# Block copies of the transposed history: sixteen on one issuing engine, or ten and six on two

### Which function is being tuned?

```python
qe = jnp.broadcast_to(query[:, None, :], history.shape)
act_in = jnp.concatenate([qe, history, qe - history, qe * history], axis=-1)
h = prelu(act_in @ W1.T + b1, a1)
h = prelu(h @ W2.T + b2, a2)
scores = jnp.where(mask, (h @ W3.T + b3)[..., 0], neg_inf)
interest = jnp.einsum('bs,bsd->bd', jax.nn.softmax(scores), history)
q, k, v = ...            # four heads of 64, from query, history, history
p = jax.nn.softmax(jnp.where(mask, q @ k / 8, neg_inf))
mha = (p @ v).reshape(B, D) @ out_w.T + out_b
z = jnp.concatenate([interest, mha], axis=-1) @ Wo.T + bo
y = prelu(layernorm(z) * ln_w + ln_b, ao)
```

### Which lines change?

SyncE issues ten of the sixteen copies of each set and GpSimd the other six, each part behind the same two waits as before. The six have semaphores of their own, and whoever waits for the copies of a set waits for both. GpSimd's program is a loop over the steps now: it issues the copies of set n + 2, and takes the root and stores the output of a block at the steps where VectorE has them.

```diff
+    FROM_SP, FROM_ACT = 10, 10
...
+        shuffled_p = [sem(f"shuffled_p{k}") for k in range(3)]
...
         def wait_shuffled(engine, n):
 
-            engine.wait_ge(shuffled[n % 3], 16 * K * K * (n // 3 + 1))
+            engine.wait_ge(shuffled[n % 3], 16 * FROM_ACT * (n // 3 + 1))
+            engine.wait_ge(shuffled_p[n % 3], 16 * (K * K - FROM_ACT) * (n // 3 + 1))
+
+        def shuffle(engine, n, first, last, landed):
+
+            engine.wait_ge(flipped, J * (n + 1))
+            at_least(engine, layer2, n - 2)
+            for x in range(first, last):
+                i, j = x % K, x // K
+                engine.dma_start(hT[j * T:(j + 1) * T, n % 3, i, :, :, :, :].rearrange("p c j g t -> p (c j g t)"),
+                                 flip[i * T:(i + 1) * T, n % 2, j, :]).then_inc(landed[n % 3], 16)
...
-            def shuffle(n):
-
-                sp.wait_ge(flipped, J * (n + 1))
-                at_least(sp, layer2, n - 2)
-                for j in range(K):
-                    for i in range(K):
-                        sp.dma_start(hT[j * T:(j + 1) * T, n % 3, i, :, :, :, :].rearrange("p c j g t -> p (c j g t)"),
-                                     flip[i * T:(i + 1) * T, n % 2, j, :]).then_inc(shuffled[n % 3], 16)
-
...
             for n in range(3, NS):
-                shuffle(n)
+                shuffle(sp, n, 0, FROM_SP, shuffled)
                 if n + RING - 3 < NS:
                     load(n + RING - 3)
...
-            for t in range(NB + 1):
+            def root(t):
                 side = slice(0, (BLOCKS[t][1] - BLOCKS[t][0]) * GB if t < NB else R_LAST)
                 pool.wait_ge(z_moments, 2 * t + 2)
                 pool.tensor_tensor(rstd[side, 1:2], rstd[side, 0:1], minus_half[side, :], ALU.pow).then_inc(z_rstd, 1)
-                if t < NB:
-                    pool.wait_ge(y_ready, t + 1)
-                    pool.dma_start(out[BLOCKS[t][0] * GB:BLOCKS[t][1] * GB, :], y[side, :]).then_inc(stored, 16)
+
+            for n in range(-2, NS + 1):
+                if n + 2 < NS:
+                    shuffle(pool, n + 2, FROM_ACT, K * K, shuffled_p)
+                for t in range(NB):
+                    if n == BLOCKS[t][1] + 2:
+                        root(t)
+                    if n == min(BLOCKS[t][1] + 3, NS):
+                        pool.wait_ge(y_ready, t + 1)
+                        pool.dma_start(out[BLOCKS[t][0] * GB:BLOCKS[t][1] * GB, :],
+                                       y[0:(BLOCKS[t][1] - BLOCKS[t][0]) * GB, :]).then_inc(stored, 16)
+            root(NB)
```

More of the change, by code:

```diff
@@ L240, in _ @@
             load(1)
-            shuffle(0)
+            shuffle(sp, 0, 0, FROM_SP, shuffled)
             load(2)
-            shuffle(1)
+            shuffle(sp, 1, 0, FROM_SP, shuffled)
             load(3)
-            shuffle(2)
+            shuffle(sp, 2, 0, FROM_SP, shuffled)
             load_weight(outw_n[:, :, :], out_w, ld_late)
```

### What does the profiler show before the change?

The page is one execution under the profiler, slowest core; times in us unless marked ns, Lnnn a source line. Parts: engine busy times, 40 slices in busy tenths (PEclk is TensorE's granted clock), DMA queues, the critical chain, the costliest instruction groups (busy, mean ns, idle before and its releaser), DMA issues.

```text
span 347.5 us, 5501 instructions
## 1 busy us (share of the span) xinstructions
PE 259.3 (75%) x1956; PEld 114.5 (33%) x1956; DVE 210.2 (60%) x350; ACT 111.7 (32%) x417; POOL 14.5 (4%) x40
## 2 busy tenths in 40 slices
PE   6759837498684887884797498575884995779984
PEld 6413212243231334331233253231332442324442
DVE  2886652753872684776557656873684677663732
ACT  3343221323440442343143323431441343123240
POOL 8100000000000000000000000000000000000100
PEclk9988869699699699896889899898797896998999
DMA  8857879746864776578577846865777587443000
GB/s 221 279 131 182 214 243 286 211 116 156 216 189 121 193 196 187 121 219 218 140 153 210 215 118 176 232 200 133 183 198 195 104 216 164 113 105 88 2 9 8
DMA packets 37743, 57.88 MB, mean 167 GB/s; under 512 B 8999, under 2 KB 11135, under 8 KB 37717
## 3 DMA queue, kind: packets, MB, share of 16 engines
q1 hardware_dynamic: 35727, 56.29, 61.3%
q0 software_dynamic: 272, 0.84, 0.8%
q10 hardware_dynamic: 1718, 0.41, 0.6%
HBM read 29.72 MB, written 0.52 MB: 87 GB/s over the span
## 4 chain that ended last, share of the span: by engine, by line
SPq 47%; PE 27%; DMA 9%; DVE 9%; issue 7%; POOLq 0%; ACT 0%; POOL 0%; DVEq 0%
SPq L232 44%; PE psum L316 23%; DMA hT<-flip 7%; DVE qhT L727 4%; DMA hist<-in_history_dram 2%; DVE h L742 2%; SPq L219 2%; PE psum L407 2%; DVE h L735 2%; PE psum L382 1%; SPq L224 1%; DVE flip L718 1%; DVE query_n L880 0%; DVE w_n L886 0%; DVE w_n L884 0%
## 5 line engine op out<-in xcount | busy, mean ns | idle before, releaser
L727 DVE TENSOR_TENSOR qhT<-hT,qn 128x1024 f32<-128x1024 f32 x52 | 63.4, 1222 | 98.8 <-DMA hT<-flip 98.8
L316 PE MATMUL psum<-h,w2T 64*64 64x250 f32 (+1 forms) x208 | 22.2, 507 | 71.2 <-DVE h L742 71.2
L316 PE MATMUL psum<-hT,w1T 128*64 128x512 f32 x208 | 66.4, 772 | 2.5 <-DMA hT<-flip 2.5
L718 DVE STREAM_TRANSPOSE flip<-hist 128x1024 f32<-128x1024 f32 x52 | 61.5, 1220 | 11.1 <-DMA hist<-in_history_dram 8.2
L316 PE MATMUL psum<-qhT,w1T 128*64 128x512 f32 x208 | 50.3, 605 | 0.0
L639 ACT ACTIVATE log_p<-log_t,small 128x250 f32<-128x250 f32 (+1 forms) x26 | 13.0, 501 | 101.6 <-DVE small L752 101.5
L624 ACT COPY qn<-qT 128x200 f32<-128x200 f32 (+1 forms) x205 | 43.2, 306 | 6.1 <-DVE qhT L727 6.0
L651 ACT ACTIVATE pooled<-psum,small 128x256 f32<-128x256 f32 x26 | 12.3, 474 | 77.5 <-PE psum L316 77.5
L316 PEld LDWEIGHTS psum<-h,w2T 64*64 64x64 f32 x208 | 6.5, 161 | 78.9 <-DVE h L742 77.4
L316 PE MATMUL psum<-hist,p_w 125*32 125x256 f32 (+1 forms) x416 | 27.8, 385 | 0.5 <-ACT p_w L645 0.5
L316 PE MATMUL psum<-hT,kq 128*32 128x256 f32 x416 | 27.3, 379 | 0.0
(11 more groups left out here) (138 smaller groups left out, 220.6 us busy)
## 6 DMA issues: line engine op xcount, KB each, us to landing
hT<-flip SPq DMA_DIRECT2D x416, 64.0 KB, 2.9
hist<-in_history_dram SPq DMA_DIRECT2D x25, 1024.0 KB, 6.6
hist<-in_history_dram SPq DMA_DIRECT2D x1, 600.0 KB, 5.8
query_n<-in_query_dram SPq DMA_DIRECT2D x2, 256.0 KB, 4.1
woT<-in_wo_t_dram SPq DMA_DIRECT2D x1, 512.0 KB, 4.2
rows_b<-in_rows_dram POOLq DMA_DIRECT2D x1, 384.0 KB, 7.3
out_dram<-w_n POOLq DMA_DIRECT2D x3, 120.0 KB, 2.5
w_n<-in_w_t_dram ACTq DMA_DIRECT2D x1, 256.0 KB, 5.4
```

The source lines that it names most:

```text
L316: return pe.matmul(o, l, r, start=first, stop=last, skip_group_check=True)
L718: dve.transpose(view(flip, (n % 2) * K * SLOTS + j * G * T, [(J * G * T, C), (SLOTS, K), (1, G * T)]), view(hist, (n % RING) * G * J * D + ...
L727: dve.tensor_tensor(view(qhT, (n % 2) * K * SLOTS + c * J * G * T, dims), view(hT, (n % 3) * K * SLOTS + c * J * G * T, dims), view(qn, (( ...
```

### What were the times without the change?

| | |
|---|---|
| time, median of three | 352.5 us |
| profiled execution, its own time | 349.52 us |
| its span in the trace | 347.5 us |
| busy: PE, DVE, ACT, POOL | 259.3, 210.2, 111.7, 14.5 us |
| mean granted clock of TensorE | 0.881 |
| DMA engines busy with the hardware queue of SyncE (q1) | 61.3% |
| chain that ended last, SyncE's queue at the copies (L232) | 44% of the span |
| the same chain, matmuls at L316 | 23% |
| copies `hT<-flip`: number, size, issue to landing | 416, 64 KB, 2.9 us |
| VectorE at L727 (`times_query`), idle before it for these copies | 98.8 us in 26 waits |
| TensorE's second layer, idle before it for VectorE | 71.2 us |

### Did it help?

The changed kernel takes 313.25 us (median of four runs, 310.63 to 316.49), the kernel before 352.37 us beside it. The ratio is 0.88, with a 95% interval of 0.8733 to 0.8866.

The account below looks back on a forecast made before the run. The prediction took SyncE's issuing to bound the steps, at 11.85 us each. Six fewer issues (3.8 us per two steps), 1 us from the clock and 0.5 us later landing gave 9.8 us, 48 us less: 304 us, range 292 to 322.

Parts of the forecast that it names:

- The main cause: In the steps, SyncE's issuing is the bound: sixteen copies take 10.7 to 11.0 us, 0.63 to 0.69 us each.
- the path over two steps: From one history load's release through sixteen copies, landing, VectorE and TensorE to the next such release: 23.7 us, falling to 19.9.
- GpSimd's price: GpSimd's issuing of the six copies: 0.58 to 0.73 us each, about 4 us a step, beside SyncE's 6.4.
- The way to a slower kernel: GpSimd's issues above 1.8 us each; at 2.1 us, 12.6 us a step and about 370 us; chance of slower 0.08.
- the landing: Copies land a little later, perhaps 0.5 us, as the DMA engines go from 61.3% to some 75% busy.
- the clock: Shorter idle times keep TensorE's clock higher, taking 1 us off VectorE's and TensorE's 10.8 us after landing.
- The sum: All terms together: 9.8 us a step, 2.0 us less over some 24 steady steps, 48 us.
- Outside the steps: The kernel's start and end, which were expected to change little.

### Why was the prediction right, and which terms were off?

The forecast was 304 us, in a range of 292 to 322 us; the measured time is 313.25 us, against 352.37 us.

**The main cause.** The kernel before was held by the rate at which one engine issues transfers. SyncE issued sixteen block copies and one history load a set, 0.64 us each, some 10.8 of the 11.84 us of a step (load to load, over 18 steps). The change takes six issues away from it, and with that the time falls to 0.88 of what it was. With those six put back on SyncE, and everything else of the change kept, the kernel took 350.35 us (1.0025 of the kernel before); with three moved in place of six it took 327.5 us. The prediction gave 0.63 to 0.69 us an issue from two sets of sixteen that took 10.7 to 11.0 us; these two give 0.67 to 0.69 us, and the lower end belongs to other sets, which took 10.0 us.

**Right: the path over two steps.** The prediction said that a load waits for a history buffer that TensorE frees, that the next set's copies stand behind this load in SyncE's queue, and that the path from there through VectorE and TensorE to the next such load takes two steps. That is so. It also said that SyncE's issuing would stop being the bound and that this path, or TensorE's work, would take over. The path did: SyncE's waits for a buffer grew from 19.0 us in ten waits to 74.4 us in nineteen. With each history load asked for one set later, so that it never waits, the changed kernel took 279.97 us (ratio 0.7985 against 0.88), so some 29 us of it are this path. The same edit on the kernel before took 335.47 us, so there the path was 16 us on top of the issuing. It also shows what the path takes from the change: with the load's wait out of the way in both kernels, the six issues are worth 55 us and not some 40.

**Right: GpSimd's price.** It was put at 0.58 to 0.73 us an issue, and is 0.499 us (156 of them, 76.7 us). The way to a slower kernel that the prediction named, issues above 1.8 us, did not come about. The Trainium skill, in "SBUF — State Buffer", section "SBUF: two separate sides", warns that GpSimd can't write the descriptors of its transfers while VectorE runs an instruction in a mode that uses two ports, one pair of which the two engines share. With this kernel's VectorE instructions nothing of it is seen: GpSimd's issues took 0.496 to 0.569 us while VectorE was busy for 67% of the span, its copies landed sooner than SyncE's (2.8 us and 4.5 us at the median), and VectorE's transposition took 1.214 us at the median (1.216 before).

**Mis-sized: the landing.** The prediction gave 0.5 us to copies that land later. Over nine passages of the chain, the last copy landed 2.15 us after its issue before, and 3.97 us now: 1.8 us for each two steps. The term was priced from the DMA engines' mean share. What decides is what is in flight at that moment, and with it a copy's place behind the load. Over 18 sets in mid-kernel, the first copy of a set landed in 5.3 us in the kernel before, the tenth in 2.6 us and the sixteenth in 2.1 us. In the changed kernel the tenth is the last: it is issued about 6.5 us after a load of 1 MB that itself needs 6.6 us to land, where the sixteenth was issued 10.7 us after it. So some 0.5 us come from its place alone; but it now lands in 3.8 us, and the other 1.2 us come with the denser traffic, GpSimd's six copies among it. With only half of each load read, the last copy landed in 2.28 us (nine passages of the chain) and the kernel took 295.05 us; with GpSimd's six left out it landed in 3.09 us and the kernel took 292.84 us. These two runs each take traffic away, and how the 1.2 us divide isn't shown.

**Mis-sized: the clock.** The prediction took 1 us off the 10.8 us that VectorE and TensorE need in each passage, since shorter idle times should keep TensorE's clock up. In the profiled execution that part is 10.9 us in the mean of seven passages (9.3 to 12.1), and was 11.0 us in the kernel before. TensorE's second layer still waits for VectorE 16 times, 46.3 us in all, and the granted clock is 0.900 and was 0.881. In the four timed executions of the changed kernel it went from 0.889 (316.49 us) to 0.931 (310.63 us). The clock rises further when the idle times go: to 0.949 over the span with the load issued one set later. The full clock is the higher of TensorE's levels, 2.4 GHz, and in the windows of the changed kernel the granted clock was 0.97 between 60 and 110 us and 0.86 between 160 and 210 us.

**The sum.** The forecast took 9.8 us a step. Measured over two steps: the issues before the last copy, put at 3.8 us less, fell by 4.2 us (10.7 to 6.5 us in the mean), the landing rose by 1.8 us, and the clock gave 0.1 us. That is 23.7 - 4.2 + 1.8 - 0.1 = 21.2 us, or 10.6 us a step, and the loads stand 10.62 us apart. So a step fell by 1.2 us and not by 2.0 us, which makes 29 us on 24 steps in place of 48 us. Outside the steps, where the prediction said that little would change, some 5 us more went, since the spans of the two profiled executions differ by 34 us. The medians differ by 39 us. That the forecast of 304 us came within 9 us of the median is in part luck: its step was 0.8 us too short, 19 us on 24 steps, and some 10 us of that came back from outside the steps and from the 5 us between these two differences.

On the DMA engines the Trainium skill says, in "DMA: Bandwidth & Descriptors", section "Issuing engines are not separate DMA queues", that transfers started by different engines run on the same 16 DMA engines and interleave, and that starting them on several engines "will only save the time on the sequencer it takes to initiate the DMA, which is usually small relative to the DMA itself". The runs agree with the first half: SyncE's ten land 0.6 us earlier when GpSimd's six are left out. One issue of 0.64 us is small beside one landing here too (2.1 to 5.3 us in the kernel before), but landings overlap and the issues of one engine don't: sixteen of them were most of a step, and that time was worth saving.

### What carries over to other kernels?

Count the issues in each engine's queue per step and multiply by the time of one: where the product comes near the length of a step, the queue is the bound, whatever the bytes, and moving issues to an idle engine pays until another path ends later. Look for a wait in the middle of a queue as well, since everything behind it waits too: here a load that needed a buffer not yet free held back copies that were ready, and asking for it one set later took the changed kernel from 313.25 to 279.97 us. The two go together: moving six issues brought some 40 us with that wait in place and 55 us without it. When transfers are issued closer together, price their landing by what is in flight just then, not by the mean share of the DMA engines.

### What did the runs show of the hardware?

- A copy of 64 KB (32 partitions of 2 KB each) took GpSimd 0.499 us to issue, less than the 0.591 us (median) that it took SyncE, and the copies that GpSimd issued landed in 2.8 us while SyncE's took 4.5 us beside them.
- The landing of a 64 KB copy from SyncE moved with its place behind a 1 MB load and with the traffic: from 5.3 us for the first of sixteen to 2.1 us for the last. The medians over all copies of a kernel mix these places: 2.9 us with sixteen in one queue, 4.5 us with ten and six, 3.9 us with ten alone, 3.0 us with half the load. With the load asked for one set later they were 3.2 us from SyncE and 3.7 us from GpSimd, at about the same share of busy DMA engines (0.80 and 0.66 of two stretches of 100 us, where the changed kernel had 0.75 and 0.73); so the mean share doesn't tell the landing.
- SyncE needs less than 0.6 us for most issues, but single ones took up to 1.78 us, in the kernel before (1.777 us) as in the changed one (1.752 us). What holds them up wasn't tried.
